# Gathers in bursts of three with longer pauses, and a wait before tile 1, in a CIN and tower kernel

### Which function is being tuned?

```python
# 1024 rows, F=24 tables, D=16; ids (1024, 24); all float32
e = stack([tbl_f[ids[:, f]] for f in range(24)], axis=1)   # (1024, 24, 16)
Xk = e                                                     # CIN, three layers of 64 maps
for W in (W0, W1, W2):
    Wr = W.reshape(24, Xk.shape[1], 64)
    Xk = einsum('bfd,bhd,fho->bod', e, Xk, Wr)
    outs.append(Xk.sum(axis=2))
h = concatenate(outs + [dense_ctx], axis=1)                # (1024, 208)
h = maximum(h @ W_top1 + b_top1, 0)                        # 512
h = maximum(h @ W_top2 + b_top2, 0)                        # 256
y = h @ W_top3                                             # (1024, 1)
```

### Which lines change?

The burst goes from six gathers to three, the scratch tile of the memset from 512 to 768 elements in each partition, and GpSimd waits, ahead of tile 1's first burst, for the store of tile 0's third part. Since the count of bursts follows BURST, there are 56 memsets instead of 28.

```diff
-PAUSE = 512
+PAUSE = 768
...
-BURST = 6
+BURST = 3
...
             for f in range(F):
                 gather(0, f, gathered_part[f // FR])
+            pool.wait_ge(part_stored[NI - 1], 16)
             for t in range(1, TILES):
                 if t >= 2:
                     wait_stored(pool, t - 2)
                 for f in range(F):
                     if f % BURST == 0:
                         pool.memset(pause_sb[:, :], 0.0).then_inc(paused, 1)
                         pool.wait_ge(paused, (F * (t - 1) + f) // BURST + 1)
```

### What did one profiled run look like?

One profiled execution on the slowest core, in us unless ns is written; L12 is line 12 of the kernel. 1 busy time (PEld: TensorE's weight loads), 2 busy tenths in 40 slices (PEclk: granted clock), 3 DMA queues, 4 the chain that ended last, 5 costly groups with the idle time before them and its releaser, 6 DMA issues.

```text
span 469.3 us, 5818 instructions
## 1 busy us (share of the span) xinstructions
PE 354.8 (76%) x2184; PEld 152.8 (33%) x2184; DVE 289.4 (62%) x277; ACT 188.7 (40%) x337; POOL 206.2 (44%) x224
## 2 busy tenths in 40 slices
PE   0063550099338897979897989799899999999977
PEld 0051210023122233334433433353344345444364
DVE  2011000089256879977887879687869898898500
ACT  1000000015126245727554564646364647646432
POOL 5777777453644646656555657465600000000000
PEclk9995555589859798989999999899989999999979
DMA  3458900006799999899989998898989899540000
GB/s 91 79 101 174 196 7 6 4 4 148 174 227 223 244 257 244 158 233 250 249 162 229 225 188 206 198 233 168 231 191 233 157 240 259 148 135 0 2 1 0
DMA packets 59262, 73.61 MB, mean 157 GB/s; under 512 B 31489, under 2 KB 36609, under 8 KB 59234
## 3 DMA queue, kind: packets, MB, share of 16 engines
q1 hardware_dynamic: 53090, 71.66, 67.1%
q0 software_dynamic: 6144, 1.59, 3.0%
HBM read 48.05 MB, written 1.58 MB: 106 GB/s over the span
## 4 chain that ended last, share of the span: by engine, by line
PE 48%; another core or an unknown queue 23%; DVE 12%; ACT 5%; DMA 5%; issue 4%; SPq 2%; DVEq 0%; ACTq 0%
PE ps_x L356 30%; DVE Z L333 10%; PE ps_tower L356 8%; PE ps_turn L356 5%; PE ps_b L356 4%; DMA C<-x_scratch 2%; ACT ps_b L554 2%; DMA x_scratch<-x_rows 1%; ACT G L584 1%; SPq L241 1%; PE ps_turn L409 1%; DVE z_q L338 1%; PE ps_turn L401 1%; DMA B_sb<-x_sb 1%
## 5 line engine op out<-in xcount | busy, mean ns | idle before, releaser
L177 POOL DMA_INDIRECT x_rows<-tbl,ids_sb x192 | 190.9, 994 | 123.0 <-DVE Z L333 47.7
L333 DVE TENSOR_TENSOR Z<-A,ps_b 128x1024 f32<-128x1024 f32 x192 | 222.5, 1215 | 29.7 <-PE ps_x L356 19.3
L356 PE MATMUL ps_x<-Z,w_sb 128*64 128x512 f32 x768 | 190.6, 619 | 0.7 <-ACT x_sb L559 0.7
L323 DVE TENSOR_TENSOR Z<-A,C 128x1024 f32<-128x1024 f32 x48 | 58.2, 1223 | 73.4 <-DMA C<-x_scratch 40.0
L356 PEld LDWEIGHTS ps_x<-Z,w_sb 128*64 128x64 f32 x768 | 52.0, 142 | 83.1 <-issue 68.4
L554 ACT COPY ps_b<-B_sb 128x1024 f32<-128x1024 f32 x45 | 46.2, 1028 | 37.4 <-DVE Z L333 31.3
L537 ACT COPY x_sb<-ps_x 128x512 f32<-128x512 f32 x16 | 9.5, 592 | 125.4 <-remote 89.1
L356 PE MATMUL ps_turn<-x_diag,x_rows 128*64 128x104 f32 x512 | 32.1, 273 | 34.0 <-ACT G L584 29.6
L571 ACT ACTIVATE x_diag<-ps_turn,mask_sb 128x192 f32<-128x192 f32 x128 | 50.6, 605 | 12.3 <-PE ps_turn L409 11.0
L356 PE MATMUL ps_x<-Z,w0s_sb 128*64 128x512 f32 x192 | 49.9, 624 | 5.2 <-DVE Z L323 3.5
L362 PE MATMUL ps_tower<-id_sb 128*128 128x128 f32 x76 | 18.1, 355 | 45.6 <-DMA x_scratch<-x_rows 26.7
(11 more groups left out here) (38 smaller groups left out, 133.8 us busy)
## 6 DMA issues: line engine op xcount, KB each, us to landing
A<-x_scratch SPq DMA_DIRECT2D x48, 512.0 KB
B_sb<-x_sb SPq DMA_DIRECT2D x90, 256.0 KB
C<-x_scratch SPq DMA_DIRECT2D x32, 512.0 KB
x_rows<-tbl,ids_sb POOLq DMA_INDIRECT x192
x_quarters<-x_scratch SPq DMA_DIRECT2D x16, 96.0 KB
x_scratch<-x_rows SPq DMA_DIRECT2D x7, 192.0 KB
w_sb<-w SPq DMA_DIRECT2D x2, 384.0 KB
C<-x_scratch SPq DMA_DIRECT2D x2, 256.0 KB
```

What stands on the lines that cost most here:

```text
L177: pool.indirect_dma_start(out=x0_rows[t % 2][:, f * D:(f + 1) * D], out_offset=None, in_=tables[f], in_offset=bass.IndirectOffsetOnAxis(ap ...
L323: nc.vector.tensor_tensor(Z[s % ZR][:, :], A[u % AS][i][:, :], C[i][:, :], ALU.mult).then_inc(z_ready, 1)
L333: nc.vector.tensor_tensor(Z[s % ZR][:, :], A[u % AS][i][:, :], ps_b[j % 2][:, :], ALU.mult)\
L356: return nc.tensor.matmul(out, lhsT, rhs, start=start, stop=stop)
```

### How long did it take before?

| what | value |
|---|---|
| time, median of 3 runs | 471.11 us (470.0 to 473.32) |
| profiled execution | 471.11 us, its span 469.3 us |
| busy share PE, DVE, ACT, POOL | 76%, 62%, 40%, 44% |
| all gathers (192), busy | 190.9 us, 994 ns each |
| pause memsets (28), busy | 15.2 us, 542 ns each |
| chain that ended last | PE 48%, "another core or an unknown queue" 23%, DVE 12% |

### What was expected?

The prediction took the kernel, where the change acts, to be bound by something GpSimd's gathers hold up. From 471 us it took 37 for earlier operands and added 4, giving 438 us, range 424 to 478.

### Did it help?

Faster: a run takes 7.2% less time than it did.

The changed kernel takes 435.72 us (median of 12 runs, 432.09 to 439.87) against 470.29 us before on the same chips: a ratio of 0.9285, interval 0.9247 to 0.9322. The profiled execution took 432.09 us, the fastest of the twelve; its span is 430.3 us.

The account below looks back on a forecast made before the run.

Parts of the forecast that it names:

- a hold by the gathers: Head: ScalarE's first copy, input ready at 68.4 us, starts only at 92.78, after a long run of GpSimd's gathers.
- what limits next: Head, tile 1: gathers end near 74 us, next unit's operands arrive at about 96 instead of 133.6, 37 us earlier.
- the pause was too short: Between bursts: 0.81 us to the next gather lets no held work through; about 1 us or more does.
- the gap of some 4 us ahead of tile 1: Start, 33.34 to near 37.2 us: with longer pauses, may let ScalarE's first copy start at about 51, 42 earlier.
- a few us from the 20.4 us: Steady state: shorter bursts may save a few us of the 20.4 that copies of G wait on "remote".
- the 4 us that gathers beside the first slots were to take back: After the head: gathers now running beside the first slots take some time back; the sum adds 4 us.
- the forecast's own main rival: Head: 1.1 us still too short, early gap too early; 40 gathers end 11 us later, 482 us; slower given 0.24.

### Why the time fell, and where the reasoning held

**The main cause.** GpSimd's run of 40 gathers (tile 1's and the first of tile 2's) held up TensorE in the head: its instructions crawled, and its signals, the semaphore updates on which ScalarE starts, came up to 32 us after the products that they stand for. A pause after every third gather instead of every sixth lets them through. The third product's signal came 24.4 us late before (68.39 to 92.75) and 0.03 after, and the first copy of ScalarE went from 92.78 us to 49.59, the third unit's first-layer sum from 143.94 to 104.26, and the rest of the kernel kept its length (272.2 us against 271.7). The parts, by their own runs: the wait alone 457.1 us, the longer write alone 464.8, bursts of three alone 446.7 (432.3 at best), bursts of three with the longer write 435.1, with the wait 434.4, all three 435.7, and the kernel before 465.8 to 470.3 on these chips. Every kernel near 435 us has the bursts of three and one of the other two parts; no kernel with bursts of six has a median below 449 us, even with gaps of 1.3 us (464.5), and of 56 runs of the kernel before one took 445.6 and all others 457 or more.

**Right, with one correction: what bounds the head.** The forecast took the stretch in which ScalarE sits before its first copy for a hold by the gathers, not for a want of data. That holds: a single gap of 3.7 us put at 50 us sped TensorE up within 2 us, and the copy came at 60.07 instead of 92.78. But the forecast let ScalarE be what is held, its input being ready. The traces' lists of semaphore updates say otherwise; in each kernel the copy follows the third signal of TensorE by 0.02 to 0.03 us:

| kernel | third product ends | its signal | copy starts |
|---|---|---|---|
| before | 68.39 | 92.75 | 92.78 |
| without the warm-up between the products | 53.55 | 93.30 | 93.32 |
| the longer write alone | 54.96 | 75.27 | 75.29 |
| bursts of three with the longer write | 49.72 | 58.56 | 58.58 |
| bursts of three alone (fastest run) | 49.97 | 50.63 | 50.66 |
| after the change | 49.53 | 49.56 | 49.59 |

The profile models the ends of matmuls, so it stays open whether the signal alone or the true end of the product came late.

**Right: what limits next.** The forecast let tile 1's gathers end near 74 us and the next unit's operands arrive at about 96; they ended at 74.0 and the operands arrived at 93.6. That bound, not the 43 us by which the first copy moved, sets the gain: 40 us in the head of the traced pair.

**Wrong: that the pause was too short.** The forecast read 0.81 us as too short and about 1 us as enough, from a copy that started 1.2 us after a run of gathers had ended, and let held work go on only inside such a gap. Gaps of 0.81 us after every third gather brought the first copy to 50.66 us in the profiled run, the fastest of four, while gaps of 1.02 and 1.31 us after every sixth left it at 75.29 and 91.87. With bursts of three and the longer write the copy came at 58.58, in the middle of a burst, after two gaps of 1.02 us had passed it by. Length alone was the wrong measure; how often the gap comes decides, as long as it isn't tiny: 0.45 us after every third gather gave 466.4 us, no gain. So neither the number of gathers in a row nor the share of time off them explains the runs alone.

**Half wrong: what the wait does.** The forecast let the gap of some 4 us ahead of tile 1 help the first copy. It does, with the wait alone (49.04 us), but in the profiled run, the longest of four, the second unit's copy then starts 21 us after its product has ended (83.50 to 104.74), and a median of 457 us is all that comes of it. With the pauses the wait adds nothing that can be measured (435.1 without it, 435.7 with it, on other chips); with the short scratch write it may steady the release, as bursts of three alone ranged from 432 to 457 us and with the wait from 429 to 438. Four and six runs don't prove that.

**Wrong, with little weight: the steady state.** The forecast counted on a few us from the 20.4 us that copies of G waited for an unnamed source. They waited 24.4 us after. These waits are late signals of TensorE too: before the copy at 164.19 us, the product ends at 161.29 and its signal comes at 164.17. The twice as many, longer memsets cost nothing there either: VectorE's products took 1215 ns on average before and after.

By the Trainium skill's page "SBUF — State Buffer", section "SBUF: two separate sides", VectorE and GpSimd exclude each other at a shared port when VectorE reads two SBUF inputs, but only against a GpSimd instruction that reads SBUF. The memset only writes, and the traces agree: the products with two SBUF inputs took 1223 ns on average with 28 memsets and with 56.

The forecast was 438 us against 435.7 measured. It came out close because its bound (tile 1) was right, whichever part of the change did the releasing. Two small errors also went against each other in the traced pair: the head gained 40 us rather than 37, and of the 4 us that gathers beside the first slots were to take back 0.5 show. The range ended at 478 us, below the 482 of the forecast's own main rival.

**Open.** Why TensorE's instructions and signals come late while gathers are issued is not shown by any trace; it is only shown that they do, and that pauses between the gathers cure it. Something that piles up during the gathers and drains when they pause would fit, as the copy before the change came 4.1 us after the last gather of the run, but no run tested it. Nor was it settled why pauses of 0.81 us after every third gather do what pauses of 1.31 after every sixth don't.

### What carries over to other kernels?

When the product that an engine waits for has ended by the profile and the engine still sits idle until a run of indirect DMAs on GpSimd ends, compare the time of the semaphore update with the end of the product: a late signal puts the delay at the sender, and the run of gathers is the suspect. Break it with pauses, try both their length and their number, and look at the first instruction that moves, not at the total. Check that later instructions aren't held instead: a single early gap here took away a delay of 24 us at the first copy, and in its trace one of 21 us stood at the second. Work out what limits next before counting the gain; here it was the next tile's gathers themselves.

### What was not expected of the hardware?

Issuing gathers of 128 rows at one every 1.25 us held up an engine that had nothing to do with them, TensorE. Its signals came up to 32 us late in the kernel before, and its warm-up crawled, with gaps that the trace puts down to "issue": with pauses of 0.45 us after every third gather at one transpose in 2.8 us for 20 us on end. In all eleven traces the updates caught from VectorE and ScalarE came within 0.02 us of the end of their instruction, and TensorE's did so too from 1.5 us after the last gather on (within 0.1 us). In the stretch from 60 to 100 us of the kernel before, the DMA engines were 5% busy, so the amount of data can't have stood in the way there.

By the Trainium skill's page "Perfetto Trace Analysis", section "DMA Instruction — SWDGE (GPSIMD)", a gather's profiled time ends when its descriptors are written, not when the data have landed. The traces agree: tile 0's last gather ends at 33.11 us after the change, and the store that waits for its data is issued at 34.44. By that rule the end of each gather's 0.95 us is the end of GpSimd's descriptor work for it, and the pauses are gaps in that work.
